# Attention scores from two half-height matmuls at once, with queries and keys split on their way out of PSUM

**Profile.** How to read it: one execution, slowest core, us unless ns; L and a number is a source line. 1 busy time by engine, 2 the same in 40 slices (tenths; PEclk the granted TensorE clock), 3 DMA queues, 4 the chain that set the end, 5 groups by cost and what they waited for, 6 DMA issues and landing times. The chain is left out here.

```text
span 435.4 us, 10002 instructions; the slowest of 8 cores (426.3 to 435.4 us)
## 1 busy us (share of the span) xinstructions
PE 390.2 (90%) x3008; PEld 347.5 (80%) x3008; DVE 354.1 (81%) x1412; ACT 296.1 (68%) x964; POOL 225.2 (52%) x373
## 2 busy tenths in 40 slices
PE   0598789999999999999999967859999999998897
PEld 0497778889988899888987856649879978887896
DVE  2769998997779975789876679786999999988683
ACT  2665699969889698896999829544654747463132
POOL 2067298866769666586798763422035206204204
PEclk9999999999999999999999989686999999998999
DMA  7932000020000200000200030010000000100000
GB/s 185 296 112 53 23 1 2 2 75 0 2 2 1 75 3 2 2 1 2 53 0 3 2 123 22 23 35 4 10 24 14 31 19 2 36 2 2 24 2 24
DMA packets 9851, 14.05 MB, mean 32 GB/s; under 512 B 3976, under 2 KB 7496, under 8 KB 9672
## 3 DMA queue, kind: packets, MB, share of 16 engines
q1 hardware_dynamic: 9800, 13.43, 10.9%
HBM read 11.64 MB, written 1.05 MB: 29 GB/s over the span
## 5 line engine op out<-in xcount | busy, mean ns | idle before, releaser
L381 POOL TENSOR_TENSOR s_sm<-s_sm,s_rinv 128x512 f32<-128x512 f32 x64 | 66.1, 1061 | 14.9 <-DVE s_rinv L815 14.9
L561 ACT ACTIVATE s_sm<-s_sm,s_nm 128x256 f32<-128x256 f32 x128 | 63.9, 522 | 1.7 <-DVE s_nm L806 1.6
L1401 ACT ACTIVATE w_raw<-w_raw,x_nmx 128x120 f32<-128x120 f32 x128 | 48.7, 383 | 8.6 <-DVE x_nmx L1634 8.4
L806 DVE CUSTOM_DVE_ANT_0 s_sm<-s_ps,s_mb 128x256 f32<-128x256 f32 x128 | 47.2, 418 | 5.1 <-PE s_ps L849 2.3
L1774 PE MATMUL x_ps<-x_x2th,wh 128*128 128x256 f32 (+1 forms) x136 | 40.1, 295 | 1.5 <-DVE x_x2tl L1504 1.5
L1318 POOL TENSOR_TENSOR x_oxl<-x_x2n_norm,x_oxh 128x256 fp32r<-128x256 f32 x8 | 6.0, 753 | 67.9 <-ACT x_oxh L1420 67.8
L575 ACT ACTIVATE s_pt<-s_ps 128x512 f32<-128x512 f32 x64 | 37.2, 606 | 5.3 <-PE s_ps L1037 5.0
L849 PE MATMUL s_ps<-s_kt,s_qt 128*128 128x256 f32 x256 | 37.1, 288 | 1.7 <-DVE s_va L791 1.7
L1774 PE MATMUL x_ps<-x_x2tl,wh 128*128 128x256 f32 (+1 forms) x136 | 38.4, 283 | 0.0
L1774 PE MATMUL x_ps<-x_x2th,wl 128*128 128x256 f32 (+1 forms) x136 | 38.4, 282 | 0.0
L1037 PE MATMUL s_ps<-idn,s_sm 128*128 128x128 f32 x256 | 36.9, 276 | 0.7 <-POOL s_sm L381 0.7
(11 more groups left out here) (231 smaller groups left out, 1357.3 us busy)
## 6 DMA issues: line engine op xcount, KB each, us to landing
w_raw<-in_w SPq DMA_DIRECT2D x8, 385.0 KB, 4.6
s_sm<-in_w SPq DMA_DIRECT2D x4, 512.0 KB, 10.0
s_pt<-in_w SPq DMA_DIRECT2D x2, 512.0 KB, 10.7
s_g1t<-in_w SPq DMA_DIRECT2D x2, 512.0 KB, 11.7
w_raw<-in_w SPq DMA_DIRECT2D x1, 1024.0 KB, 7.3
x<-in_x SPq DMA_DIRECT2D x1, 768.0 KB, 14.0
x_kbd<-front_r SPq DMA_DIRECT2D x48, 15.0 KB, 1.8
out_dram<-x_ob SPq DMA_DIRECT2D x3, 256.0 KB, 2.1
```

The lines of the kernel that those rows point to most:

```text
L381: nc.gpsimd.tensor_tensor(two, two, rinv[:, u % DEEP, 2 * j:2 * j + 2].unsqueeze(2) .broadcast_to([P, 2, L]), ALU.mult).then_inc(pr_ready[ ...
L561: ins = nc.scalar.activation(sm[:, u % DEEP, h, :], sm[:, u % DEEP, h, :], ACT.Exp, bias=nm[:, u % DEEP, h:h + 1], scale=-1.0, accum_out=r ...
L806: ins = nc.vector.tensor_tensor_reduce(out=sm[:, u % DEEP, h, :], in0=fb.bank(s)[:, i * L:(i + 1) * L], in1=mb[:, t, :], scale=-SCALE, sca ...
L1401: ins = nc.scalar.activation(lm[:, t, h, :], lm[:, t, h, :], ACT.Exp, bias=nmx[:, t, h:h + 1], scale=-1.0, accum_out=sm[:, t, h:h + 1])
```

**Old kernel.**

- time, median of 3 runs: 434.74 us (433.85 to 435.56)
- profiled execution: its time, span of its slowest core: 437.3 us, 435.4 us
- tensor engine, matmuls: 390.2 us busy (90%), 3008 matmuls
- vector engine: 354.1 us (81%)
- scalar engine: 296.1 us (68%)
- GpSimd: 225.2 us (52%)

**Computes.**

```python
# self-attention, C=256, 16 query heads, 4 key heads, D=64, on the normed x
q, k, v = x @ Wq, x @ Wk, x @ Wv;  q, k = rope(q), rope(k);  v = v * sigmoid(x @ Wvg + bvg)
qI, kI, wI = x @ Wqi, x @ Wki, sigmoid(x @ Wwi)            # indexer, 4 heads of 64, one key head
I = einsum('blh,blhs->bls', wI, sigmoid(einsum('blhd,bsd->blhs', qI, kI) + bi))
# each query attends to the 64 keys of largest I
out = softmax(q @ k_sel.T * D ** -0.5) @ v_sel
x = x + (out * sigmoid(x @ Wog + bog)) @ Wo
# cross-attention to 120 context rows, 16 heads of 16, masked, weights times group_prob
p = softmax((xn @ wq + bq) @ (ctx @ wk + bk).T / 4 + neg) * group_prob
x = x + (p @ (ctx @ wv + bv)) @ wo + bo
# feed-forward, 8 experts (I=128) all computed, 2 of them weighted by a grouped top-k gate
```

**Modification.** Queries and keys are no longer stacked in SBUF. In self-attention the rotated queries of two heads are turned together, unrounded, and the scalar and vector engines split them into a high part (`qt["h"]`) and a low part (`qt["l"]`) as they take them out of PSUM; the keys, written twice side by side, are turned so that rows 0 to 63 and rows 64 to 127 both hold them. The indexer's queries and keys are projected already turned. Each score then is three matmuls that contract 64 rows, for two heads in turn: one head in the lower rows into one bank, the other in the upper rows into another. The weight columns are permuted so that the four heads come out as before. Cross-attention does the same with its block-diagonal tile, four heads to a half. There the reciprocal of the row sums is taken before it is widened, and GpSimd widens it. Both orders are new.

```diff
-NIDX = HI * D + D + HI
+NIDX = HI * D + 2 * D + HI
 NPJ = RG * D + 2 * D
 ROT = RG * D + D
-ST = RG * 2 * D + 3 * D
...
 SELF_ORDER = ordered("""
...
-        ist, iqt, ikt, score, t1 = both.index
+        iq, ik, score, t1 = both.index
...
         g1t = sb("g1t", [P, HT, L])
-        t2, rs = sb("t2", [P, T, ROT]), sb("rs", [P, T, ROT])
-        st = sb("st", [P, T, ST], R)
-        kt = sb("kt", [P, 2, 2, L], R)
-        qt = sb("qt", [P, 2, RG, L], R)
+        t2, rs = sb("t2", [P, T, ROT]), sb("rs", [P, 2, T, ROT + D])
+        kt = {m: sb("kt" + m, [P, 2, L], R) for m in "hl"}
+        qt = {m: sb("qt" + m, [P, 2, 2, L], R) for m in "hl"}
...
-                    if n >= T:
-
-                        pool.wait_ge(stacked, n - 1)
-                    nc.gpsimd.tensor_tensor(rs[:, t, :], t1[:, t, :], t2[:, t, :], ALU.add).then_inc(summed, 1)
-                elif kind == "b_r":
-
-                    g, t = a
-                    n = (k * G + g) * T + t
-                    q = rs[:, t, 0:RG * D].rearrange("p (h d) -> p h d", d=D)
-                    qs = st[:, t, 0:RG * 2 * D].rearrange("p (h s d) -> p h s d", s=2, d=D)
-                    key, ks = rs[:, t, RG * D:ROT], st[:, t, RG * 2 * D:ST].rearrange("p (s d) -> p s d", d=D)
-
-                    pool.wait_ge(rounded, n + 1)
-                    nc.gpsimd.tensor_tensor(qs[:, :, 1, :], q, qs[:, :, 0, :].bitcast(F), ALU.subtract)
-                    nc.gpsimd.tensor_tensor(ks[:, 1, :], key, ks[:, 0, :].bitcast(F), ALU.subtract)\
-                        .then_inc(stacked, 1)
+                    if n >= 2 * T:
+
+                        u = divmod(k * G + g - 2, G)
+                        fb.wait_full(pool, ("b_qx",) + u)
+                        fb.wait_full(pool, ("b_kx",) + u)
+
+                    nc.gpsimd.tensor_tensor(rs[:, g % 2, t, ROT:ROT + D], t1[:, t, RG * D:ROT], t2[:, t, RG * D:ROT], ALU.add)
+                    nc.gpsimd.tensor_tensor(rs[:, g % 2, t, 0:ROT], t1[:, t, :], t2[:, t, :], ALU.add).then_inc(summed, 1)
...
+                elif kind == "a_iq":
+
                     fa.wait_full(act, s)
                     if k:
 
-                        act.wait_ge(wt_ready, T * k)
-
-                        fa.wait_full(act, ("a_iqx", k - 1, HI // 2 - 1))
-
-                        fa.wait_full(act, ("a_ikx", k - 1))
+                        fa.wait_full(act, ("si", k - 1, T - 1, 1))
+                    nc.scalar.activation(iq["h"][:, :, :], fa.bank(s)[:, :].rearrange("p (j l) -> p j l", l=L),
+                                         ACT.Copy).then_inc(iq_hi, 1)
...
-                elif kind == "b_r":
-
-                    g, t = a
-                    n = (k * G + g) * T + t
-
-                    act.wait_ge(summed, n + 1)
-                    if n >= T:
-
-                        fb.wait_full(act, ("b_qx",) + divmod(k * G + g - 1, G) + (RG // 2 - 1,))
-
-                        fb.wait_full(act, ("b_kx",) + divmod(k * G + g - 1, G))
-                    q = rs[:, t, 0:RG * D].rearrange("p (h d) -> p h d", d=D)
-                    qs = st[:, t, 0:RG * 2 * D].rearrange("p (h s d) -> p h s d", s=2, d=D)
-                    key, ks = rs[:, t, RG * D:ROT], st[:, t, RG * 2 * D:ST].rearrange("p (s d) -> p s d", d=D)
-                    nc.scalar.activation(qs[:, :, 0, :], q, ACT.Copy)
-                    nc.scalar.activation(ks[:, 0:3:2, :], key.unsqueeze(1).broadcast_to([P, 2, D]), ACT.Copy)\
-                        .then_inc(rounded, 1)
                 elif kind == "b_kx":
 
                     g, = a
                     fb.wait_full(act, s)
-                    fb.drained(nc.scalar.activation(kt[:, g % 2, :, :],
-                               fb.bank(s)[:, :].rearrange("p (h l) -> p h l", l=L), ACT.Copy), s)
+                    nc.scalar.activation(kt["h"][:, g % 2, :], fb.bank(s)[:, 0:L], ACT.Copy).then_inc(kt_hi, 1)
                 elif kind == "b_qx":
 
-                    g, j = a
+                    g, = a
                     fb.wait_full(act, s)
-                    fb.drained(nc.scalar.activation(qt[:, g % 2, 2 * j:2 * j + 2, :],
-                               fb.bank(s)[:, :].rearrange("p (h l) -> p h l", l=L), ACT.Copy), s)
+                    nc.scalar.activation(qt["h"][:, g % 2, :, :], fb.bank(s)[:, :].rearrange("p (j l) -> p j l", l=L),
+                                         ACT.Copy).then_inc(qt_hi, 1)
...
+                elif kind == "b_kx":
+
+                    g, = a
+
+                    dve.wait_ge(kt_hi, k * G + g + 1)
+                    fb.drained(nc.vector.tensor_tensor(kt["l"][:, g % 2, :], fb.bank(s)[:, 0:L],
+                                                       kt["h"][:, g % 2, :].bitcast(F), ALU.subtract), s)
+                elif kind == "b_qx":
+
+                    g, = a
+
+                    dve.wait_ge(qt_hi, k * G + g + 1)
+                    fb.drained(nc.vector.tensor_tensor(qt["l"][:, g % 2, :, :],
+                                                       fb.bank(s)[:, :].rearrange("p (j l) -> p j l", l=L),
+                                                       qt["h"][:, g % 2, :, :].bitcast(F), ALU.subtract), s)
...
+            def scores(fills, names, queries, keys):
+
+                for i in range(2):
+                    for n, (m, o) in enumerate(PRODUCTS):
+                        for half, name in enumerate(names):
+                            rows = slice(half * D, (half + 1) * D)
+                            ins = mm(fills.bank(name)[:, i * L:(i + 1) * L], queries(m, rows, i), keys(o, rows),
+                                     n == 0, n == len(PRODUCTS) - 1)
+                            if i and n == len(PRODUCTS) - 1:
+                                fills.filled(ins, name)
...
+                elif kind == "a_iq":
+
                     if k == 0:
                         weights_here(O_PJ)
 
                     fa.wait_drained(pe, ("a_xt", k))
                     fa.wait_free(pe, s)
-                    fa.filled(project(fa.bank(s)[:, 0:NIDX], lambda m, c: xnt[m][:, k % 2, c, t * P:(t + 1) * P],
-                                      weight(O_IDX, NIDX, 0, NIDX), CT), s)
-                elif kind == "a_iqx":
-
-                    j, = a
+                    for j in range(HI // 2):
+                        ins = project(fa.bank(s)[:, j * L:(j + 1) * L], weight(O_IDX, NIDX, j * P, P),
+                                      lambda m, c: xnt[m][:, k % 2, c, :], CT)
+                    fa.filled(ins, s)
+                elif kind == "a_ik":
+
+                    fa.wait_drained(pe, ("a_xt", k))
+                    fa.wait_free(pe, s)
+                    project(fa.bank(s)[:, 0:L], weight(O_IDX, NIDX, HI * D, P), lambda m, c: xnt[m][:, k % 2, c, :], CT)
                     for t in range(T):
-
-                        fa.wait_drained(pe, ("a_ix", k, t))
-                    fa.wait_free(pe, s)
-                    for i in range(2):
-                        for t in range(T):
-                            o = i * L + t * P
-                            h = 2 * j + i
...
-                    pe.wait_ge(stacked, T * (k * G + g + 1))
+                    pe.wait_ge(summed, T * (k * G + g + 1))
+                    fb.wait_free(pe, s)
+                    for t in range(T):
+                        ins = nc.tensor.transpose(fb.bank(s)[:, t * P:(t + 1) * P], rs[:, g % 2, t, RG * D:ROT + D],
+                                                  idn[:, :])
+                    fb.filled(ins, s)
+                elif kind == "b_qx":
+
+                    g, = a
+
+                    pe.wait_ge(summed, T * (k * G + g + 1))
                     fb.wait_free(pe, s)
                     for i in range(2):
                         for t in range(T):
-                            o, f = i * L + t * P, RG * 2 * D + i * D
-                            ins = nc.tensor.transpose(fb.bank(s)[:, o:o + P].bitcast(R), st[:, t, f:f + P], idr[:, :])
-                    fb.filled(ins, s)
-                elif kind == "b_qx":
-
-                    g, j = a
-
-                    pe.wait_ge(stacked, T * (k * G + g + 1))
-                    fb.wait_free(pe, s)
-                    for i in range(2):
-                        for t in range(T):
-                            o, h = i * L + t * P, 2 * j + i
-                            ins = nc.tensor.transpose(fb.bank(s)[:, o:o + P].bitcast(R), st[:, t, h * P:(h + 1) * P],
-                                                      idr[:, :])
+                            o = i * L + t * P
+                            ins = nc.tensor.transpose(fb.bank(s)[:, o:o + P], rs[:, g % 2, t, i * P:(i + 1) * P], idn[:, :])
                     fb.filled(ins, s)
                 elif kind == "b_s":
 
-                    u, j = k * G * T + a[0], a[1]
+                    u = k * G * T + a[0]
                     g, t = u // T % G, u % T
 
                     fb.wait_drained(pe, ("b_kx", k, g))
 
-                    fb.wait_drained(pe, ("b_qx", k, g, j))
```

(153 more changed lines are left out.)

118 lines of the change are left out of this document (35 added, 83 removed).

**Predicted.** It took the tensor engine as full through most of self-attention and both tensor and vector engines as nearly full in the second part. 434.7 - 5 - 7 gave about 423 us, with 412 to 434 holding it 8 times in 10.

**Effect.** New time over old: 0.9688, so faster.

The kernel takes 421.2 us (421.03 to 422.87) against 435.15 us (433.85 to 436.47) before on the same chip: a ratio of 0.9688, 95% interval 0.9649 to 0.9727, 14 us less. The forecast was 423 us.

The account below looks back on a forecast made before the run.

Parts of the forecast that it names:

- 5 us were given to self-attention: Self-attention: gain counted after weight loads and a fuller vector engine, out of 16 us less tensor work over four batches.
- 7 us to the second part: Cross-attention and feed-forward: gain counted from paired score matmuls and small reciprocals together, 7 us.
- the routing chain keeps its length, so I count 7 us: Cross-attention and feed-forward: an unshortened routing chain limits the gain to 7 us, despite larger savings on both engines.
- 13 us off the vector engine: Cross-attention: sixteen widened reciprocals of 0.92 us each shrink to small ones, 13 us less on the vector engine.
- 10 us off the tensor engine: Cross-attention: 96 matmuls of 480 columns, at least 0.2 us apart, take half when paired, about 10 us less.
- 4.1 us less tensor work per batch: Self-attention: savings on scores and transposes, less dearer indexer projections, make 4.1 us per batch, 16 us over four.
- Scores: Self-attention, per batch: 64 matmuls become 96 run in pairs, 2.1 us less; the indexer's 16 become 24, worth 0.5 us.
- Turns: Self-attention transposes, per batch: 48 at 0.10 become 24 at 0.14, 1.4 us less; the indexer's 12 go, 1.2 us.
- The indexer's projections: Self-attention, per batch: 30 projection matmuls instead of 12 cost about 1.1 us more.
- The forecast's own discount: Self-attention: less-covered weight loads eat a third or more and the vector engine has little slack, 16 us cut to 5.
- The vector engine's added 17.6 us: Self-attention: two subtractions per group out of PSUM move to the vector engine, 4.4 us per batch, 17 in all.
- The danger named: Halves do not overlap: scores cost 5.2 us more per batch against 1.5 saved, ending near 447 us; slower had chance 0.09.

**Why the time was right and the sum behind it was not.**

The forecast of 423 us for a measured 421.2 rests on two errors that nearly cancel: 5 us were given to self-attention, which brought 1 to 2, and 7 us to the second part (cross-attention and feed-forward), which brought about 12. That the two met at 423 is luck.

**The main cause.** The kernel became faster because the reciprocals of the softmax sums are taken on 16 columns instead of 128. That took 12.1 us off the vector engine in the second part (16 instructions of 0.92 us, 14.0 us with their overlap, became 8 of 0.24 us; GpSimd copies the result out wide in 0.41 us each). With that edit alone the old kernel took 424.5 instead of 435.2 us, 10.6 of the 14 us. Behind 255 us the tensor engine was idle for 12.1 instead of 19.4 us, and the same matmuls kept it busy for 151.5 instead of 155.5 us, at a granted clock between 255 and 300 us of 0.93 instead of 0.87 of full speed. With the edit undone alone, the new kernel took 436.8 instead of 421.2 us; the idle time rose from 17.2 to 27.6 us, and in it the wait for the attention probabilities from 0.7 to 6.0 us.

**The step that failed in the second part** is "the routing chain keeps its length, so I count 7 us". Of 13 us off the vector engine and 10 us off the tensor engine it let 7 through, as if the routing chain held the rest. It did not hold the vector engine's part. Before, the vector engine was busy for 28.53 of 30 us and the tensor engine for 28.76 with gaps. In the traces the probabilities come behind a double reciprocal of 1.75 us on the vector engine, and the tensor engine, which needs them or the PSUM bank that their product frees, waited 4.0 us for them, up to 1.6 us at a time. Freed of that, it ran 30.00 of the same 30 us, with the old order too (98.3 instead of 94.8 us of the hundred from 300 us on). The 12.1 us off the vector engine brought 10.6 us.

**The paired logits were over-valued, in size and in effect.** The forecast took 10 us off the tensor engine. Start to start, six matmuls went from 1.29 to 0.86 us, 6.9 us over 16 blocks, because entering and leaving the half-height mode (matmuls that contract 64 rows, two at a time) costs about 0.1 us each. Pairs and new order together gave only 1.3 us over the reciprocals alone (423.2 against 424.5 us; 2.5 us by the ratios): the tensor engine lost 5.9 us of work and gained about as much in waits, for the context's load (4.2 us) and for the norm ahead of the experts (5.2 us), and its granted clock between 255 and 300 us fell from 0.93 to 0.77. In the new order the pairs are needed all the same: without them it took 427.5 us. The new operations in nearly the old order took 432.5 us, 11.3 us more than the new kernel; 6.6 us more busy time for the same matmuls on the slowest cores, at a lower granted clock (0.71 instead of 0.77 between 255 and 300 us), is part of it. Which of that run's moves did it, the order or some evictions that had to move with it, stays open.

**Self-attention: the halves overlap, but the sum was too large and left out the neighbours.** The forecast was 4.1 us less tensor work per batch. Here a matmul is priced from its start to the next one's, summed over all of self-attention (mean of the eight cores) and divided by the four batches:

- Scores: 8.1 us became 7.1. That is 1.0 us and not 2.1, and 0.3 instead of 0.5 us for the indexer's.
- Turns (transposes on the tensor engine): forty-eight rounded ones of 0.09 us became twenty-four plain ones of 0.12 us, 1.5 us less against 1.4 forecast; the indexer's twelve were worth 1.1 us and not 1.2. The forecast's 0.10 and 0.14 us were read from first start to last end, which overlaps the next group.
- The indexer's projections cost 2.1 us more and not 1.1. Its two projections of 4 columns take twelve matmuls of 0.11 us, 1.3 us for next to no work. With ten of the twelve left out the kernel took 418.3 us, 3.0 us less, and self-attention ended 4.3 us earlier.
- The matmuls that the change leaves alone took 1.4 us more. The forecast had no term for them. 0.8 us of this is the softmax weights' turns, which stand beside the half-height blocks: eight of them took 1.02 us ahead of a half-height block and 0.85 us ahead of a full-height one.

So 7.2 us in four batches were saved where the edit was made and 5.6 us were lost around it. All of self-attention's matmuls took 230.3 us before and 228.6 after, and 1 to 2 us reached the time (423.2 us with the old self-attention, 421.2 with the new). No wait kept the rest: from 60 to 200 us the tensor engine has no gaps in either kernel, but for under 0.5 us on two cores of the kernel before. Part of the loss is the granted clock from 200 us to the end of self-attention, 0.97 on seven of the eight cores instead of 1.00; how much was not tried. The forecast's own discount, from 16 to 5 us for weight loads and a fuller vector engine, named neither. The vector engine's added 17.6 us were counted rightly and did not take the pace over.

**What held.** The danger named, that the halves do not overlap, did not come: two are over in the 0.28 us of one. (Its own terms, 3.7 us more in each of four batches, add up to 449.5 us and not to the 447 it gave, if the reciprocals bring nothing.)

**What to carry to other kernels.**

Where two engines are both busy for over nine tenths of a stretch, weigh a change first by what it takes off the one that the other waits for in order; a reduction taken before it is widened, and widened on an idle engine, can outdo a rewrite of the matmuls. Price matmuls from start to start, with the entry and exit of a half-height block and what its neighbours lose, and price a projection of a few columns like one of 256. Then undo each part alone and also do it alone: the pairs looked like 6.3 us when undone, and with their order brought 1.3 us when added. Compare busy time for the same matmuls as well as waits: where it differs, look at the granted clock.

**What the runs showed of the hardware.**

- The vector engine's reciprocal costs 0.92 us on 128 columns and 0.24 us on 16, some 6 ns per column, while a subtraction of 512 columns out of PSUM takes 0.68 us. A reciprocal over broadcast input pays for every copy.
- Two matmuls that contract rows 0 to 63 and 64 to 127 into different banks end together; the next pair starts 0.12 us on with 256 columns. The change between half and full height costs about 0.1 us each way inside the block, and neighbours lose too: eight turns took 1.02 us ahead of such a block and 0.85 us ahead of a full-height one.
- The tensor engine's granted clock is 0.50 of full speed, the lower of its two levels (1.2 instead of 2.4 GHz), from 260 to 270 us in the kernel after, where the engine had been busy for 4.05 of the 10 us ahead of it. The same matmuls behind 255 us kept it busy for 155.5 us at a granted clock of 0.87 between 255 and 300 us and for 151.5 us at 0.93.
- A matmul of 4 columns occupies the tensor engine for 0.11 us, against 0.12 us for 256 columns. By the Trainium skill's TensorEngine Tiling (Array Packing), Instruction Overhead, a matmul of one column has the same latency as one of 60. Here, at 128 rows and 128 weight columns, the flat stretch goes further: 4 columns cost nearly what 256 do.
